# Square roots on ScalarE in place of GpSimd's powers, and ten weight units moved out of the group stage

## The chip, the cores and the metric

The kernel runs on one core of a Trainium2 chip. A core has five engines that run their own instruction streams in order and meet only through semaphores: TensorE (PE in the profile: matrix products and transposes, into the eight PSUM banks), VectorE (DVE), ScalarE (ACT), GpSimd (POOL) and SyncE (SP, which here only issues DMA transfers). The metric is the device time of one execution in microseconds (us); lower is better.

## The reference, cut to what matters

The input is a batch of 32 audio clips of 125 frames with 64 features. A convolution with 9 taps turns each into 117 tokens of 128 features; a decayed linear attention and a mixture of experts follow, with a layer norm ahead of each of the two.

```python
def _layernorm(x, axis=-1, eps=1e-05):
    m = jnp.mean(x, axis=axis, keepdims=True)
    v = jnp.var(x, axis=axis, keepdims=True)
    return (x - m) / jnp.sqrt(v + eps)

h = tok(x)          # conv, scaled by the window's norm, tanh, + bias, relu
h = h + attn(_layernorm(h))      # k, v, q; decayed sum over earlier tokens; Wo
h = h + moe(_layernorm(h))       # top 2 of 8 experts by xt @ gate_w.T, softmax of the two

def kan_linear(x, base_w, spline_w, scaler, grid):
    base = jax.nn.silu(x) @ base_w.T
    sb = b_splines(x, grid)      # 8 cubic B-splines of each feature
    spline = jnp.einsum('nic,oic->no', sb, spline_w * scaler[..., None])
    return base + spline

def expert_ffn(...):             # 128 -> 256 twice, product, 256 -> 128
    h1 = kan_linear(x, b1, s1, c1, gh)
    h2 = kan_linear(x, b2, s2, c2, gh)
    return kan_linear(h1 * h2, b3, s3, c3, gf)
```

The change touches two things in it: `sqrt(v + eps)` of the two layer norms, and `spline_w * scaler`, the product of each spline weight with its scaler, which does not depend on the tokens.

## The kernel before, in words

**Group stage.** The 32 clips are taken in 8 groups of 4. A program of ten steps (`for it in range(NSTEP)`) is written out for every engine; step `it` holds the convolution's end and the first layer norm of group `it`, the attention of group `it-1`, and the routing of group `it-2`. The order inside a step is the order of the calls at the end of the file, and each engine follows it strictly.

The first layer norm of a group runs like this. DVE takes mean and variance (`bn_stats`, `bn_aggr` in `dve_moments1`, L733) and adds eps (L738); POOL raises that to the power -0.5 (`pool_rstd1`, L624); DVE forms -mean times that (`dve_shift1`, L748); ACT applies both to the four clips (`act_xn`, L532). PE then transposes the result (L395), ACT copies it out of PSUM (L544), and PE makes k, q (L406, L411), v (L424) and the scores (L435); in the steps that have one, the next group's convolution (L381) stands in four parts between them. DVE takes v (L772), the router's logits of the group before (L844) and the masked scores `am` (L783), and goes on to the next group's moments. From one `shift1` to the next is one turn of this loop, and the second layer norm (L821 eps, L635 power, L759 shift, L575 applied) runs beside it, one step behind.

POOL also sends the routed rows: for each group eight indirect DMAs (L652) scatter the tokens to the list of their expert. POOL's order in a step is: second power, the eight scatters of the group before, first power.

**Weight units.** The 48 blocks of spline weights (6 for each of 8 experts) are read into 12 slots of SBUF, multiplied by their scaler by DVE (one instruction of 128x1024 elements, L347, a unit) and, but for the first expert's six, stored again to DRAM by SP. Five units are done in each step: four near its start, one at its end (`WPS = 5`).

**Between the stages** DVE computes tables that say which rows and which expert each tile has (L1311 to L1348). SP writes eight pad blocks (L945), waits for the last scatters and loads the first rows of tokens (L952).

**Tile stage.** 66 tiles of 128 routed tokens. For each tile ACT and DVE build the spline features of the input (`cubes_in`, L1359, L1361, L1353), PE does the hidden layers (72 matmul instructions, L1048), DVE and ACT build the features of the product (ending in `right_mid`, L1432), PE does the last layer three tiles later (36, L1060), and POOL adds the rows to the output. DVE's `cubes_in` of tile t+1 waits until the hidden layers of tile t-1 have been read (L1353). SP loads the six weight blocks again where a tile begins a new expert. The first tiles are written out, the rest run in a loop of two tiles.

Of the kernel before, what the change touches and what calls it, by code (L numbers as in the profile page):

```python
# [7 lines left out]
ACT = mybir.ActivationFunctionType  # L8
# [27 lines left out]
WPS = 5  # L36
# [9 lines left out]
assert NT % 2 == 0 and NG % 2 == 0  # L46
# [4 lines left out]
for _name, _n in (("ident", D), ("decay", S), ("before", S), ("ones", D), ("expert", NE),  # L51
                  ("dump", 1), ("token", B), ("tile", NT + 1), ("half", B), ("minushalf", GB),
                  ("band", S), ("b_tok", D), ("b_v", S), ("b_o", D), ("region", NE)):
    _cols[_name] = (_at, _at + _n)
    _at += _n
# [3 lines left out]
def constants():  # L59
# [18 lines left out]
    put("minushalf", np.full((D, GB), -0.5))  # L78
# [4 lines left out]
def audio_tower(nc, xtok, x2, wconv, wattn, battn, wgate, wraw, wbase, consts, out):  # L83
    with ExitStack() as ctx:
# [56 lines left out]
        wsq = sb("wsq", [S, B])  # L141
        wnorm = sb("wnorm", [S, B])
# [10 lines left out]
        ve1 = [sb(f"ve1{p}", [S, GB]) for p in range(2)]  # L153
# [11 lines left out]
        ve2 = [sb(f"ve2{p}", [S, GB]) for p in range(2)]  # L165
# [44 lines left out]
        def tokens(b, n):  # L210
# [26 lines left out]
            "hb_ready", "stats1", "aggr1", "var1", "rstd1_ready", "shift1_ready", "xn_ready", "xnT_done", "xnT_ready",  # L237
            "q_done", "k_done", "v_done", "qT_ready", "kT_ready", "v_ready", "scores_done", "am_ready", "o_done", "h2_ready", "stats2", "aggr2", "var2", "rstd2_ready", "shift2_ready",
# [77 lines left out]

        def sp_weights(sp, it):

            for n in range(it * WPS, min(it * WPS + WPS, NWB)):
                sp_unit(sp, n)  # L320
# [27 lines left out]

        def dve_weight(dve, it, i):

            if it * WPS + i < NWB:
                dve_unit(dve, it * WPS + i)

# [168 lines left out]

        def act_xn(act, g):
# [91 lines left out]

        def pool_rstd1(pool, g):

            if not 0 <= g < NG:
                return
            p = g % 2  # L620
            pool.wait_ge(s["var1"], g + 1)
            if due(g - 1):
                pool.wait_ge(s["xn_ready"], g - 1)
# [3 lines left out]
        def pool_rstd2(pool, g):  # L627

            if not 0 <= g < NG:
                return  # L630
            p = g % 2
            pool.wait_ge(s["var2"], g + 1)
            if due(g - 1):
                pool.wait_ge(s["x2_ready"], g - 1)
            pool.tensor_tensor(rstd2[p][:], ve2[p][:], const("minushalf", S), ALU.pow  # L635
                               ).then_inc(s["rstd2_ready"], 1)
# [88 lines left out]
        def dve_moments1(dve, g):  # L725
# [9 lines left out]
            dve.wait_ge(s["aggr1"], g + 1)  # L735
            if due(g - 1):
                dve.wait_ge(s["rstd1_ready"], g - 1)
            nc.vector.tensor_scalar(ve1[p][:], mv1[p][:, :, 1], EPS_LN, None, ALU.add).then_inc(s["var1"], 1)  # L738

        def dve_shift1(dve, g):  # L740
# [4 lines left out]
            dve.wait_ge(s["rstd1_ready"], g + 1)  # L745
            if due(g - 1):
                dve.wait_ge(s["xn_ready"], g - 1)
            nc.vector.scalar_tensor_tensor(shift1[p][:], mv1[p][:, :, 0], -1.0, rstd1[p][:], ALU.mult, ALU.mult  # L748
                                           ).then_inc(s["shift1_ready"], 1)

        def dve_shift2(dve, g):
# [4 lines left out]
            dve.wait_ge(s["rstd2_ready"], g + 1)  # L756
            if due(g - 1):
                dve.wait_ge(s["x2_ready"], g - 1)
            nc.vector.scalar_tensor_tensor(shift2[p][:], mv2[p][:, :, 0], -1.0, rstd2[p][:], ALU.mult, ALU.mult  # L759
# [48 lines left out]
        def dve_moments2(dve, g):  # L808
# [9 lines left out]
            dve.wait_ge(s["aggr2"], g + 1)  # L818
            if due(g - 1):
                dve.wait_ge(s["rstd2_ready"], g - 1)  # L820
# [713 lines left out]
```

## Time and profile before

| | |
|---|---|
| runs | 1021.89 us median of 3 (1018.93 to 1023.76) |
| the profiled execution | 1024.15 us, of which span 1022.5 us |
| PE busy, share of the span | 941.8 us, 92% |
| PE weight loads | 914.7 us, 89% |
| DVE | 856.2 us, 84% |
| ACT | 628.7 us, 61% |
| POOL | 265.8 us, 26% |
| chain that ended last | PE 84%, DVE 5%, POOL 4%, issue 3%, DMA 2%, ACT 1% |

The span runs from the first to the last instruction of the profiled execution. The chain that ended last is followed back from the last instruction, at each step to what released it. An engine's share is an average over the group stage, the gap between the stages and the tile stage, which have different limits; the first matmul of the first tile stands at 194.56 us.

### The profile page before, as it was taken

How to read it: one execution, taken by the hardware profiler on the slowest of the kernel's cores; microseconds unless marked ns; L12 is line 12 of the kernel's file. 1: busy time of each engine (PE TensorE's matmuls, PEld its weight loads, DVE VectorE, ACT ScalarE, POOL GpSimd, SP SyncE). 2: the span in 40 equal slices, each digit the busy share in tenths (PEclk: the TensorE clock that was granted, in tenths of full speed). 3: DMA queues.
4: the chain of work that ended last, by engine and by line, in shares of the span. 5: the costliest groups of instructions: out<-in, count | busy, mean ns of one | idle time of the engine just before them, and what ended most of it. 6: DMA issues, size and time to landing. Idle time of an engine off the chain costs nothing.

```text
span 1022.5 us, 26670 instructions
## 1 busy us (share of the span) xinstructions
PE 941.8 (92%) x7970; PEld 914.7 (89%) x7970; DVE 856.2 (84%) x1813; ACT 628.7 (61%) x1467; POOL 265.8 (26%) x221
## 2 busy tenths in 40 slices
PE   6888863499999999999999999999999999999985
PEld 5676743499999999999999999999999999999974
DVE  3888887389888888888888888888888888888954
ACT  1334341486766677777776667777777666777731
POOL 2157777101112212121112212111111121212113
PEclk9797966599999999999999999999999999999999
DMA  8999995221000100000015685200000001000001
GB/s 330 368 369 374 374 377 203 71 85 32 11 11 10 12 12 10 13 10 10 10 23 182 212 254 167 57 13 10 10 10 10 10 10 12 11 11 12 6 3 11
DMA packets 57223, 95.36 MB, mean 93 GB/s; under 512 B 9256, under 2 KB 38920, under 8 KB 57064
## 3 DMA queue, kind: packets, MB, share of 16 engines
q1 hardware_dynamic: 42440, 86.56, 24.1%
q0 software_dynamic: 14752, 8.44, 6.1%
q8 instruction: 13, 0.21, 0.1%
q14 instruction: 18, 0.15, 0.0%
HBM read 267.40 MB, written 32.82 MB: 294 GB/s over the span
## 4 chain that ended last, share of the span: by engine, by line
PE 84%; DVE 5%; POOL 4%; issue 3%; DMA 2%; ACT 1%; SPq 0%; DVEq 0%; POOLq 0%
PE bank L1048 51%; PE bank L1060 26%; POOL routed L652 4%; PE bank L381 2%; PE bank L406 1%; DMA xs<-x 1%; PE bank L1037 1%; PE bank L411 1%; DMA wg<-wgate 1%; ACT xn L532 1%; PE bank L476 1%; PE bank L424 0%; DVE feat_mid L1432 0%; PE bank L435 0%; DVE feat_mid L1426 0%
## 5 line engine op out<-in xcount | busy, mean ns | idle before, releaser
L1048 PE MATMUL bank<-feat_in,wb 128*128 128x128 f32 x4752 | 544.0, 276 | 4.2 <-DVE feat_in L1386 4.2
L1048 PEld LDWEIGHTS bank<-feat_in,wb 128*128 128x128 f32 x4752 | 538.6, 193 | 4.4 <-DVE feat_in L1386 4.4
L1060 PE MATMUL bank<-wb,feat_mid 128*128 128x128 f32 x2376 | 278.4, 276 | 11.0 <-DVE feat_mid L1432 11.0
L1060 PEld LDWEIGHTS bank<-wb,feat_mid 128*128 128x128 f32 x2376 | 272.4, 193 | 11.8 <-DVE feat_mid L1432 11.8
L1233 POOL DMA_INDIRECT out<-ye,tag x66 | 124.4, 1885 | 485.6 <-ACT ye L1169 451.8
L1142 ACT ACTIVATE g<-bank 128x256 f32<-128x256 f32 x66 | 25.3, 384 | 229.8 <-PE bank L1048 229.8
L1426 DVE SCALAR_TENSOR_TENSOR feat_mid<-u_mid,p_mid 128x256 f32<-128x256 f32 x264 | 94.6, 421 | 2.3
L1110 ACT ACTIVATE dist_mid<-u_mid 128x256 f32<-128x256 f32 x264 | 87.5, 405 | 1.4 <-DVE u_mid L1394 1.4
L1241 POOL DMA_DIRECT2D tag<-routed x66 | 37.3, 566 | 187.1 <-DMA out<-ye,tag 176.0
L652 POOL DMA_INDIRECT routed<-rows,pos x64 | 79.9, 1248 | 22.8 <-issue 22.8
L1353 DVE SCALAR_TENSOR_TENSOR feat_in<-th_in,u_in 128x128 f32<-128x128 f32 x66 | 19.3, 292 | 74.1 <-PE bank L1048 74.1
L1412 DVE TENSOR_TENSOR a_mid<-a_mid,m_mid 128x1024 f32<-128x1024 f32 x66 | 80.7, 1223 | 0.5 <-ACT a_mid L1160 0.5
L1420 DVE SCALAR_TENSOR_TENSOR p_mid<-a_mid,z_mid 128x1024 f32<-128x1024 f32 x66 | 80.7, 1222 | 0.2
L1432 DVE TENSOR_TENSOR feat_mid<-p_mid,feat_mid 128x1024 f32<-128x1024 f32 x66 | 80.6, 1221 | 0.0
L1414 DVE SCALAR_TENSOR_TENSOR z_mid<-z_mid,m_mid 128x1024 f32<-128x1024 f32 x66 | 80.5, 1219 | 0.0
L1160 ACT ACTIVATE a_mid<-m_mid 128x1024 f32<-128x1024 f32 x66 | 69.2, 1049 | 8.2 <-DVE m_mid L1406 8.1
L1162 ACT ACTIVATE z_mid<-m_mid 128x1024 f32<-128x1024 f32 x66 | 69.1, 1047 | 0.0
L1153 ACT ACTIVATE dist_mid<-dist_mid 128x1024 f32<-128x1024 f32 x66 | 68.9, 1044 | 0.0
L381 PE MATMUL bank<-wc,xs 128*117 128x128 f32 (+1 forms) x320 | 53.9, 313 | 11.1 <-DMA wg<-wgate 10.1
L1110 ACT ACTIVATE dist_in<-u_in 128x128 f32<-128x128 f32 x264 | 60.0, 297 | 4.4
L381 PEld LDWEIGHTS bank<-wc,xs 128*117 128x117 f32 (+1 forms) x320 | 45.3, 205 | 16.8 <-DMA wg<-wgate 10.1
L1380 DVE SCALAR_TENSOR_TENSOR feat_in<-u_in,p_in 128x128 f32<-128x128 f32 x264 | 58.9, 287 | 0.1
(134 smaller groups left out, 958.7 us busy)
## 6 DMA issues: line engine op xcount, KB each, us to landing
wb<-w_scaled SPq DMA_DIRECT2D x390, 512.0 KB
wst<-wraw SPq DMA_DIRECT2D x48, 576.0 KB, 7.9
wb<-wbase SPq DMA_DIRECT2D x396, 64.0 KB
w_scaled<-wst SPq DMA_DIRECT2D x42, 512.0 KB, 8.1
xr<-routed SPq DMA_DIRECT2D x66, 64.0 KB, 1.8
xs<-x SPq DMA_DIRECT2D x8, 250.0 KB, 6.3
out<-h SPq DMA_DIRECT2D x8, 234.0 KB
tag<-routed POOLq DMA_DIRECT2D x66, 1.0 KB, 2.0
```

Of the source, the lines that this page charges most:

```text
L381: mm = pe.matmul(conv_ps[p][:, b, :], xs[p][0:n, b * L + 2 * j:b * L + 2 * j + S], wc[0:n, j * D:(j + 1) * D], start=(j == 0), stop=(j == ...
L652: pool.indirect_dma_start(routed, bass.IndirectOffsetOnAxis(pos[g % 3][:, i:i + 1], 0), rows[g % 3][:, i // TOPK, i % TOPK, :], None).then ...
L1048: mm = pe.matmul(hid_ps[p][k // 2][:, k % 2, :], wb[k][:, c, :], feat_in[p][:, c, :], start=(c == 0), stop=(c == KC - 1))
L1060: mm = pe.matmul(y_ps[p], feat_mid[p][:, c, f, :], wb[4 + f][:, c, :], start=(f == 0 and c == 0), stop=(f == 1 and c == KC - 1))
L1110: a = nc.scalar.activation(dist[:, i], u[:], ACT.Abs, scale=2.0 / H_GRID, bias=1.0 / H_GRID - (i + 1))
L1160: nc.scalar.activation(a2_mid[:], m_mid[:], ACT.Square, scale=ROOT_HALF, bias=2 * ROOT_HALF).then_inc(s["a2_mid_ready"], 1)
L1233: pool.indirect_dma_start(out, bass.IndirectOffsetOnAxis(tag[p][:, 1:2].bitcast(I32), 0), ye[p][:], None, compute_op=ALU.add).then_inc(s[" ...
L1412: nc.vector.tensor_tensor(a2_mid[:], a2_mid[:], m_mid[:], ALU.mult).then_inc(s["x_mid_ready"], 1)
L1414: nc.vector.scalar_tensor_tensor(z2_mid[:], z2_mid[:], -1.0, m_mid[:], ALU.mult, ALU.mult).then_inc(s["y_mid_ready"], 1)
L1420: nc.vector.scalar_tensor_tensor(p_mid[:], a2_mid[:], 2.0 / 3.0, z2_mid[:], ALU.add, ALU.min).then_inc(s["p_mid_ready"], 1)
L1426: a = nc.vector.scalar_tensor_tensor(feat_mid[p][:, i], u_mid[p][:], left_of(i), p_mid[:, i], ALU.is_lt, ALU.mult)
L1432: nc.vector.tensor_tensor(feat_mid[p][:, NP:NB], p_mid[:], feat_mid[p][:, 0:NP], ALU.subtract).then_inc(s["feat_mid_ready"], 1)
```

## The change

The two powers leave POOL. ACT takes the square root of variance + eps (`act_sd1`, `act_sd2`), and DVE takes its reciprocal at the head of `dve_shift1` and `dve_shift2`; the two additions of eps leave DVE. `Sqrt` and `Tanh` are in different tables of ACT, so that each of the steps 0 to 8 now loads two tables: an activation of one column into a buffer that nobody reads (`act_table`) fixes where.

The units per step become 5, 5, 4, 4, 4, 3, 3, 3, 4, 3 (38 in all). Units 38 to 41 are done by DVE after the last scatters have landed and ahead of tile 0; units 42 to 47 follow tiles 0 (two), 1, 3, 4 and 5. SP stores them behind the loads that it issues there. DVE's loop over tiles begins two tiles later.

```diff
-WPS = 5
+UNITS_OF = (5, 5, 4, 4, 4, 3, 3, 3, 4, 3)
+LATE = 38
+BEFORE = tuple(range(LATE, LATE + 4))
+BESIDE = {0: (42, 43), 1: (44,), 3: (45,), 4: (46,), 5: (47,)}
...
+        def act_sd1(act, g):
...
+            act.wait_ge(s["aggr1"], g + 1)
...
+            nc.scalar.activation(sd1[p][:], mv1[p][:, :, 1], ACT.Sqrt, bias=EPS_LN).then_inc(s["sd1_ready"], 1)
...
+        def act_table(act, at, f):
+
+
+            nc.scalar.activation(unread[:, at:at + 1], const("ones", S)[:, 0:1], f)
...
-            pool.tensor_tensor(rstd1[p][:], ve1[p][:], const("minushalf", S), ALU.pow
-                               ).then_inc(s["rstd1_ready"], 1)
...
-            nc.vector.tensor_scalar(ve1[p][:], mv1[p][:, :, 1], EPS_LN, None, ALU.add).then_inc(s["var1"], 1)
...
+            dve.wait_ge(s["sd1_ready"], g + 1)
+            if due(g - 1):
+                dve.wait_ge(s["xn_ready"], g - 1)
+            nc.vector.reciprocal(rstd1[p][:], sd1[p][:]).then_inc(s["rstd1_ready"], 1)
             dve.wait_ge(s["rstd1_ready"], g + 1)
...
+            def late_store(n):
+                sp.wait_ge(s["w_scaled_by_dve"], n + 1)
+                sp.dma_start(w_scaled[n], wst[n % SLOTS][:, 0:BLK]).then_inc(w_stored[n % SLOTS], 16)
+
+            for n in BEFORE:
+                late_store(n)
...
                     first_blocks(t)
+                    for n in BESIDE.get(t - 1, ()):
+                        late_store(n)
...
-                act_xn(act, it)
+                if it <= NG:
+                    act_table(act, 2 * it, ACT.Sqrt)
+                    act_sd1(act, it)
+                    act_xn(act, it)
+                    act_sd2(act, it - 1)
+                    act_table(act, 2 * it + 1, ACT.Tanh)
...
             for it in range(NSTEP):
-                pool_rstd2(pool, it - 2)
                 pool_rows(pool, it - 3, 0, GB * TOPK)
-                pool_rstd1(pool, it)
...
-                for i in range(4 if it > 0 else 2):
-                    dve_weight(dve, it, i)
+                ahead = units_of(it)[:2] if it == 0 else units_of(it)[:-1]
+                for n in ahead:
+                    dve_unit(dve, n)
...
+                if isinstance(t, int):
+                    for n in BESIDE.get(t, ()):
+                        dve_unit(dve, n)
+
+
+            for g in range(NG - 3, NG):
+                dve.wait_ge(rows_sent[g % 3], all_sent(g))
+            for n in BEFORE:
+                dve_unit(dve, n)
```

Where this moves instructions, three places. First ScalarE at the end of step 3, from the copy of the routed rows of group 1 to the next step's first activations; `xn` is the normalised group, `sd` a standard deviation, `xnT` the copy of the transposed group. Before:

```order
L585 ACTIVATE rows1<-rows1 117x4x128
L532 ACTIVATE xn1<-h1,shift11,rstd11 117x128 x4
L544 ACTIVATE xnT1<-bank2 128x468
L575 ACTIVATE rows2<-h20,shift20,rstd20 117x128 x4
L519 ACTIVATE y0<-bank0,wscale 117x128 x4
```

And now:

```order
L617 ACTIVATE rows1<-rows1 117x4x128
L553 ACT_TABLE_LOAD
L553 ACTIVATE unread<-cst 117x1
L537 ACTIVATE sd11<-mv11 117x4
L564 ACTIVATE xn1<-h1,shift11,rstd11 117x128 x4
L548 ACTIVATE sd20<-mv20 117x4
L553 ACT_TABLE_LOAD
L553 ACTIVATE unread<-cst 117x1
L576 ACTIVATE xnT1<-bank2 128x468
L607 ACTIVATE rows2<-h20,shift20,rstd20 117x128 x4
L524 ACTIVATE y0<-bank0,wscale 117x128 x4
```

The first table load stands where ACT waits for `shift1` anyway; the second stands between `xn` and the copy `xnT`, on which PE's k waits.

Second VectorE in the same step, from the moments of group 3 to those of group 2. Before:

```order
L733 BN_AGGR mv11<-st11 117x2 x4
L738 TENSOR_SCALAR ve11<-mv11 117x4
L796 TENSOR_TENSOR h20<-bank4,hb0 117x512
L805 BN_STATS st20<-h20 117x6 x4
L748 SCALAR_TENSOR_TENSOR shift11<-mv11,rstd11 117x4
L816 BN_AGGR mv20<-st20 117x2 x4
L821 TENSOR_SCALAR ve20<-mv20 117x4
```

And now:

```order
L743 BN_AGGR mv11<-st11 117x2 x4
L806 TENSOR_TENSOR h20<-bank4,hb0 117x512
L815 BN_STATS st20<-h20 117x6 x4
L754 RECIPROCAL rstd11<-sd11 117x4
L756 SCALAR_TENSOR_TENSOR shift11<-mv11,rstd11 117x4
L826 BN_AGGR mv20<-st20 117x2 x4
```

The two additions (`ve`) are gone and the reciprocal stands right ahead of the shift that uses it.

Third VectorE between the tables and the second tile, with the units in their new places (`wst`):

```order
L1367 TENSOR_TENSOR tile_new<-eidx 1x66
L357 TENSOR_TENSOR wst<-wst 128x1024 x4
L1378 TENSOR_TENSOR a_in<-a_in,z_in 128x512
L1380 TENSOR_TENSOR z_in<-z_in 128x512
L1372 SCALAR_TENSOR_TENSOR feat_in<-th_in,u_in 128x128
```

Before, the row of `tile_new` (L1348) is followed at once by `a_in` (L1359); the four units now stand between them.

## Rows read from the trace of the kernel before

**Rows 1.** Busy times, granted clock (PEclk), DMA share, GB/s: one stretch of the tile stage.

```profile
194.56:1000.00 805.44, 798.87 (x7109) 798.44 (x7110) 704.31 (x1299) 557.22 (x1296) 153.08 (x125) 0.99 0.17 41
```

**Rows 2.** The chain that ended last, between the stages: start, length, what.

```profile
181.72 2.46 DMA routed<-rows,pos
```

**Rows 3.** What DVE waited for, 43 to 160 us: total, times, longest.

```profile
DVE lg L844 <- PE bank L476: 4.5, 3, 1.5
DVE shift L748 <- POOL rstd L624: 3.7, 3, 1.3
```

**Rows 4.** Busy times, PEclk, by turns of the loop, from shift1 to shift1.

```profile
59.70:76.05 16.35, 13.72 (x101) 11.57 (x100) 14.52 (x57) 7.13 (x18) 12.47 (x10) 1.00 0.95 349
76.05:93.84 17.79, 15.89 (x94) 12.81 (x95) 14.75 (x55) 7.35 (x18) 12.61 (x10) 0.81 1.02 380
93.84:111.48 17.64, 16.15 (x100) 13.23 (x99) 14.76 (x56) 7.31 (x18) 12.59 (x10) 0.81 1.01 378
111.48:127.84 16.36, 13.39 (x98) 11.25 (x97) 14.52 (x57) 7.13 (x18) 12.60 (x10) 1.00 1.02 364
127.84:144.08 16.24, 10.58 (x56) 7.83 (x56) 14.58 (x55) 7.13 (x18) 12.60 (x10) 0.74 1.03 386
```

**Rows 5.** PE's instructions in time: start, length, line, count, [idle before <-releaser].

```profile
61.60 0.62 PE L395 MATMUL bank<-cst,xn 117*128 117x117 f32 x4 [1.39 <-ACT xn L532]
...
63.43 1.05 PE L406 MATMUL bank<-xnT,wa 128*128 128x468 f32 x2
...
68.59 1.05 PE L435 MATMUL bank<-qT,kT 128*117 128x117 f32 x8
...
77.95 1.04 PE L395 MATMUL bank<-cst,xn 117*128 117x117 f32 x4 [3.13 <-ACT xn L532]
...
95.72 1.04 PE L395 MATMUL bank<-cst,xn 117*128 117x117 f32 x4 [1.49 <-ACT xn L532]
...
99.11 1.93 PE L406 MATMUL bank<-xnT,wa 128*128 128x468 f32 x2
...
131.42 1.93 PE L406 MATMUL bank<-xnT,wa 128*128 128x468 f32 x2 [0.65 <-ACT xnT L544]
```

**Rows 6.** DVE in time, the turn from 59.72 to 76.05.

```profile
69.89 0.63 DVE L783 TENSOR_TENSOR am<-bank,cst 117x468 f32<-117x468 f32 x1
...
76.05 0.16 DVE L748 SCALAR_TENSOR_TENSOR shift<-mv,rstd 117x4 f32<-117x4 f32 x1 [1.34 <-POOL rstd L624]
...
77.08 0.18 DVE L898 RECIPROCAL rows<-e 117x4 f32<-117x4 f32 x1
```

**Rows 7.** DVE's groups by line, 43.5 to 160 us: the units.

```profile
L347 DVE TENSOR_TENSOR wst<-wst 128x1024 f32<-128x1024 f32 x36 | 42.1, 1220 | 0.0
```

**Rows 8.** ACT in time: the only table load, and one step.

```profile
5.85 1.28 ACT L504 ACT_TABLE_LOAD   x1 [5.85 <-DMA xt<-xtok]
...
59.90 1.65 ACT L532 ACTIVATE xn<-h,shift,rstd 117x128 f32<-117x128 f32 x4 [3.35 <-DVE shift L748]
62.25 0.56 ACT L544 ACTIVATE xnT<-bank 128x468 f32<-128x468 f32 x1 [0.71 <-PE bank L395]
...
70.62 0.20 ACT L606 ACTIVATE e<-dlg 117x4 f32<-117x4 f32 x1 [3.23 <-DVE dlg L863]
```

**Rows 9.** SP's queue in time: the eight pad blocks.

```profile
172.99 8.23 SPq L945 DMA_DIRECT2D routed<-padrow  x8
```

**Rows 10.** DVE in time, ahead of tile 0 and in the tile stage.

```profile
190.75 0.69 DVE L1359 TENSOR_TENSOR a_in<-a_in,z_in 128x512 f32<-128x512 f32 x1 [10.27 <-ACT a_in L1134]
...
205.77 0.29 DVE L1353 SCALAR_TENSOR_TENSOR feat_in<-th_in,u_in 128x128 f32<-128x128 f32 x1 [6.29 <-PE bank L1048]
...
244.75 1.22 DVE L1432 TENSOR_TENSOR feat_mid<-p_mid,feat_mid 128x1024 f32<-128x1024 f32 x1
...
248.24 0.29 DVE L1353 SCALAR_TENSOR_TENSOR feat_in<-th_in,u_in 128x128 f32<-128x128 f32 x1 [1.07 <-PE bank L1048]
```

**Rows 11.** PE in time: a last layer in the tile stage.

```profile
248.15 4.18 PE L1060 MATMUL bank<-wb,feat_mid 128*128 128x128 f32 x36
```

More of the change, by code:

```diff
@@ L45 @@
 ROOT_SIXTH = 6.0 ** -0.5
-assert NT % 2 == 0 and NG % 2 == 0
+BEFORE = tuple(range(LATE, LATE + 4))
+BESIDE = {0: (42, 43), 1: (44,), 3: (45,), 4: (46,), 5: (47,)}
+assert NT % 2 == 0 and NG % 2 == 0 and sum(UNITS_OF) == LATE
 _cols = {}
@@ L51 @@
 for _name, _n in (("ident", D), ("decay", S), ("before", S), ("ones", D), ("expert", NE),
-                  ("dump", 1), ("token", B), ("tile", NT + 1), ("half", B), ("minushalf", GB),
+                  ("dump", 1), ("token", B), ("tile", NT + 1), ("half", B),
                   ("band", S), ("b_tok", D), ("b_v", S), ("b_o", D), ("region", NE)):
@@ L152, in audio_tower @@
         mv1 = [sb(f"mv1{p}", [S, GB, 2]) for p in range(2)]
-        ve1 = [sb(f"ve1{p}", [S, GB]) for p in range(2)]
+        sd1 = [sb(f"sd1{p}", [S, GB]) for p in range(2)]
         rstd1 = [sb(f"rstd1{p}", [S, GB]) for p in range(2)]
@@ L164, in audio_tower @@
         mv2 = [sb(f"mv2{p}", [S, GB, 2]) for p in range(2)]
-        ve2 = [sb(f"ve2{p}", [S, GB]) for p in range(2)]
+        sd2 = [sb(f"sd2{p}", [S, GB]) for p in range(2)]
         rstd2 = [sb(f"rstd2{p}", [S, GB]) for p in range(2)]
@@ L315, in sp_unit, with units_of @@
             sp_raw(sp, n + AHEAD)
+        def units_of(it):
+            at = sum(UNITS_OF[:it])
+            return range(at, at + UNITS_OF[it])
         def sp_weights(sp, it):
-            for n in range(it * WPS, min(it * WPS + WPS, NWB)):
+            for n in units_of(it):
                 sp_unit(sp, n)
@@ L521, in act_tanh, with act_sd2 @@
             a.then_inc(s["tanh_done"], 1)
+        def act_sd1(act, g):
+            if not 0 <= g < NG:
+                return
+            p = g % 2
+            act.wait_ge(s["aggr1"], g + 1)
+            if due(g - 1):
+                act.wait_ge(s["rstd1_ready"], g - 1)
+            nc.scalar.activation(sd1[p][:], mv1[p][:, :, 1], ACT.Sqrt, bias=EPS_LN).then_inc(s["sd1_ready"], 1)
+        def act_sd2(act, g):
+            if not 0 <= g < NG:
+                return
+            p = g % 2
+            act.wait_ge(s["aggr2"], g + 1)
+            if due(g - 1):
+                act.wait_ge(s["rstd2_ready"], g - 1)
+            nc.scalar.activation(sd2[p][:], mv2[p][:, :, 1], ACT.Sqrt, bias=EPS_LN).then_inc(s["sd2_ready"], 1)
+        def act_table(act, at, f):
+            nc.scalar.activation(unread[:, at:at + 1], const("ones", S)[:, 0:1], f)
         def act_xn(act, g):
@@ L755, in dve_shift2 @@
             p = g % 2
-            dve.wait_ge(s["rstd2_ready"], g + 1)
+            dve.wait_ge(s["sd2_ready"], g + 1)
             if due(g - 1):
                 dve.wait_ge(s["x2_ready"], g - 1)
+            nc.vector.reciprocal(rstd2[p][:], sd2[p][:]).then_inc(s["rstd2_ready"], 1)
+            dve.wait_ge(s["rstd2_ready"], g + 1)
             nc.vector.scalar_tensor_tensor(shift2[p][:], mv2[p][:, :, 0], -1.0, rstd2[p][:], ALU.mult, ALU.mult
@@ L1297, in _ @@
                 dve_hb(dve, it)
-                for i in range(4 if it > 0 else 2, 5):
-                    dve_weight(dve, it, i)
+                for n in units_of(it)[len(ahead):]:
+                    dve_unit(dve, n)
             done = [0]
@@ L1463, in _ @@
             tile_step(0, 0)
-            for t in range(1, 4):
+            for t in range(1, 6):
                 tile_step(t, t % 2)
-            with dve.Fori(2, NT // 2 - 1) as j:
+            with dve.Fori(3, NT // 2 - 1) as j:
                 tile_step(j * 2, 0)
```

35 lines of the change are left out of this document (5 added, 30 removed).

## The prediction

> **What bounds the kernel now.** I read the busy times by stretch first. In the tile stage PE is busy for 798.87 of 805.44 us at a granted clock of 0.99 [rows 1]: nothing that DVE, ACT or POOL do less of there can shorten it, and it can only be delayed. So the change must earn its time before the first matmul of the first tile, and it only moves the end as far as it moves that point.
>
> The chain of waits tells what sets that point: it goes through the last scatter of routed rows, which begins at 181.72 and lands 2.46 us later, at 184.18 [rows 2]. The scatters of the last group wait for its places, and these for the turns of the group loop. So the question is how long a turn is, from one `shift1` to the next.
>
> The waits of DVE show two releasers there: GpSimd's power ahead of `shift1` (3.7 us in three of the turns) and PE's logits (4.5 us in three others) [rows 3]. The turns fall into two kinds [rows 4]. Two of the four full ones take 16.35 and 16.36 us at a clock of 1.00, that is 2.4 GHz throughout; two take 17.79 and 17.64 us at 0.81, part of the turn at 1.2 GHz. In the long kind k begins 3.39 us after the transposes (95.72 to 99.11), in the short kind 1.83 us after them (61.60 to 63.43) [rows 5].
>
> In a short turn POOL is last: its first power stands behind eight scatters, and `shift1` waits 1.34 us for it [rows 6]. In a long turn POOL is done in time and PE is last. DVE is busy for 14.5 to 14.8 us in both kinds [rows 4], five units of 1.22 us among them [rows 7]; it is the bound in neither.
>
> **The change part by part.** *Powers off POOL.* A short turn loses its wait: 16.33 - 1.34 = 14.99 us from 59.72 to 74.71 [rows 6]. With a unit less, `am` no longer starts late on DVE (69.89) but when PE's scores end, at about 69.5 (PE's next matmuls start 0.89 after 68.59) [rows 5, 6]: 0.4 us less, 14.6. In a long turn nothing goes, since nobody waited for POOL there.
>
> *Square root and reciprocal.* A root of 117x4 on ACT is like the row of `e`, 0.20 us, and it runs while DVE still does `h2` and its statistics. The reciprocal (0.18 [rows 6]) is new on the path to the shift; the addition of eps leaves the same path. I set +0.05 for a turn, with bounds of -0.2 and +0.3.
>
> *Two table loads in a step.* The trace has one load, of 1.28 us, ahead of everything else [rows 8]. The load of Sqrt falls into the 3.35 us that ACT waits for `shift1` [rows 8] and costs nothing. The load of Tanh does not: behind it stand `xnT`, the second layer norm's rows, the next tanh, and PE's k waits for `xnT`. In the short turn `xn` ends at 61.55; the second root, the load and the activation that nobody reads add 0.20 + 1.28 + 0.20, so that `xnT` starts at about 63.2 in place of 62.25 and ends at 63.8 [rows 8]. PE fills the time until 63.43 with a part of the convolution [rows 5], so 0.4 us shows. In a long turn the transposes begin at 95.72, as `xn` ends; 1.68 later `xnT` starts and ends at 97.9, 1.2 us ahead of k at 99.11 [rows 5]: nothing shows. In the turn without convolution PE already waits 0.65 us for `xnT` [rows 5]; there the load moves `xnT` by 0.55 us, and all of that shows. What a load costs from its start to the next use is bounded by the row from below (1.28 us, since the engine is held), and from above by the same place: the next activation begins at 10.04, 4.19 us after the load's start, and waits for data, so any tail up to that is hidden there. I take 1.28, the row itself; the upper end, 2.9 us more at each return to Tanh, would show nearly whole in short turns and for about 1.7 us in long ones, some +14 us over the stage.
>
> The Trainium skill speaks against this change here: "ScalarE: Activation LUTs", section "What ACT_TABLE_LOAD costs", puts about 1.28 us on the load, as the row does, and 1.38 us of drain on top, 2.66 us for a switch. No row here shows that tail. By that figure the stage would end as in the second rival below.
>
> *Units moved.* Ten units (12.2 us of DVE) leave the steps from step 2 on, but the turns there wait for PE or POOL, not for DVE. Beyond the 0.4 us above they buy only more waiting, so I price the rest at zero; if DVE were the bound, a turn would gain up to 2.4 us.
>
> **Turns summed.** Short: 14.6 + 0.4 + 0.05 = 15.1. Long: 17.7 + 0.05 = 17.75. Which kind a turn is depends on the clock. After the wait for POOL had left PE idle for 3.13 us the clock was at the lower level; after 1.39 us it was at the upper, after 1.49 us at the lower again [rows 5]. Without the POOL wait the idle time would be about 1.5 us in every turn, where the rows stand on both sides, so I take two short and two long: 65.7 against 68.1 us in the four turns from 59.7 to 127.84 [rows 4]: -2.4. All short would be -7.7, all long +2.9.
>
> The rest of the stage: the turn without convolution (16.24 us [rows 4]) loses about 1.0 us of POOL wait (3.7 less two times 1.34) and gains 0.55 + 0.15: -0.3. The last step has the exposed Tanh load too, and a reciprocal on the way to the second shift, with no POOL wait to give back: +0.7. The two turns ahead of 59.7 have no wait for POOL worth naming; I give them the reciprocal (+0.2) and the reciprocal with a part of the Tanh load (+0.3). The sum is -1.5 us.
>
> *Between the stages.* The last unit of the stage now stands ahead of the tables and holds the pad blocks back by 1.1 us on top of the 0.7. They are issued within 8.23 us from 172.99 [rows 9], so that the last would go out at 183.0 in place of 181.2, and the last scatter would land at about 184.9; so that is level with it, and I put 0. Units 38 to 41 take 4 x 1.22 = 4.9 us from 184.2, to 189.1; DVE stands idle until 190.75 for ACT's first square [rows 10], so they are hidden with 1.6 us to spare. Their stores go out behind the row loads of tiles 0 to 2. If that cover were gone they would cost up to 4.9.
>
> *Beside the tiles.* The two units behind tile 0 fall into the 6.29 us that DVE waits there [rows 10]. Behind tiles 3 to 5 DVE waits 1.07 us a tile for PE [rows 10], and a unit is 0.15 us longer, on one tile more where DVE has not caught up. The last product of the middle features ends at 245.97 (244.75 + 1.22) and PE takes it at 248.15 [rows 10, 11]: 2.2 us of slack, so it is 0; without the slack it is at most 3 x 1.2.
>
> So the profiled execution of 1024.15 us would come to 1022.6. It lies 2.3 us above the median of the runs shown; from the median, 1021.89, the same sum gives 1020.4, which I forecast, with a range of its own of 1015 to 1026 from the ends with all turns short and all long.
>
> **The rivals.** *The clock stays up.* With POOL off the path PE idles less ahead of each turn; if every turn runs at 2.4 GHz, the four full ones give -7.7 and the last two about -2 each (k at 1.05 in place of 1.93, q likewise [rows 5]): -11 in all, 1011 us. For it: two turns of rows 4 at 1.00. Against it: the fall after only 1.49 us of idle [rows 5], and no convolution to fill PE in the last two.
>
> *The way back to Tanh costs two loads' time, not one.* Its place is ACT, between `xn` and `xnT`; the price is 1.28 us more for each of nine returns, 2.56 in all. Short turns become 16.4, long ones 17.85: 68.5 against 68.1, +0.4; the turn before them +1.6, the one without convolution +1.0, the last step +2.0, the first +0.2. Sum +5.2, 1027 us, slower. It decides from about 0.3 us of tail on, where the gain of 1.5 is used up. For it: nothing in the trace excludes a tail behind the one load. Against it: no row shows it. The section of the Trainium skill named above, with its 2.66 us for a switch, would make this rival the forecast.
>
> *DVE becomes the bound beside the tiles.* Units 45 to 47 exceed DVE's 1.07 us of slack; if `feat_mid` comes late to PE, 3.6 us go, 1024 us. Against it: the 2.2 us of slack [rows 10, 11].
>
> **How the numbers follow.** Forecast 0.60, clock up 0.15, dear switch 0.17, DVE beside the tiles 0.08. A measurement of this kernel tells about 0.5%, 5.1 us, from no change: below 1016.8 is faster, above 1027.0 slower. Faster: 0.14 of the clock case and 0.08 of the forecast's low end, 0.22. Slower: 0.10 of the dear switch, 0.02 each of the other two, 0.14. The rest, 0.64, is same. The range reaches to 1014 and 1029, which leaves out the outer part of the clock case and the far end of the switch.
>
> **What would show it.** `shift1` follows the statistics on DVE with no wait for a root; POOL's scatters start at the places. On ACT `xnT` starts about 1.7 us after `xn` ends, not 0.7; if it is near 3.0, the second rival holds. Turns fall near 15.1 or 17.75 with the granted clock telling which; DVE's wait for logits grows. The first tile's first matmul stands about 1.5 us earlier than 194.56 and the tiles follow each other as closely as before. I am wrong if the turns shrink with the number of units (then DVE was the bound), if PE waits for `feat_mid` in tiles 4 to 6, or if `a_in` of tile 0 waits for DVE's units.

## The result, and the profile after

The changed kernel takes 1015.03 us, median of 6 executions (1014.53 to 1016.44), the kernel before 1022.6 us beside it (median of 6): a ratio of 0.9935, 95% interval 0.9921 to 0.9949. The change saves 7.6 us where 1.5 us were forecast. The time lies inside the range of 1015 to 1026 us by 0.03 us. That low end stood for four short turns, of which one came, so that the range holds it is in part luck. It is on the other side of the half per cent that was to tell faster from the same.

By the two profiled executions (1015.31 us, span 1013.5, against 1024.15, span 1022.5) the gain lies here:

| stretch | before | after | difference | forecast |
|---|---|---|---|---|
| start to the first `shift1` | 26.32 | 25.70 | -0.6 | 0 |
| first two turns | 33.40 | 29.32 | -4.1 | +0.5 |
| four full turns [rows 4] | 68.1 | 63.5 | -4.6 | -2.4 |
| turn without convolution [rows 4] | 16.24 | 15.11 | -1.1 | -0.3 |
| last `shift1` to the first matmul of tile 0 | 50.48 | 52.49 | +2.0 | +0.7 |
| tile 0 to the end of the span | 827.94 | 827.38 | -0.6 | 0 |

The tile stage is what it was: the stretch that answers to [rows 1], of the same length, has PE busy for 799.10 of 805.44 us.

```profile
186.12:991.56 805.44, 799.10 (x7114) 798.25 (x7115) 710.92 (x1306) 557.23 (x1296) 152.30 (x125) 0.99 0.19 45
```

The turns of the loop after the change, from one `shift1` to the next, answer to [rows 4]; the columns are the same (length, busy time of PE, PEld, DVE, ACT, POOL, granted clock, DMA share, GB/s):

```profile
25.70:40.19 14.49, 12.38 (x84) 9.79 (x82) 14.21 (x31) 7.61 (x16) 0.00 (x0) 1.00 1.04 402
40.19:55.02 14.83, 12.77 (x93) 10.78 (x93) 12.54 (x49) 10.18 (x24) 0.00 (x0) 1.00 1.03 414
55.02:71.22 16.20, 14.82 (x98) 12.10 (x98) 13.38 (x54) 10.35 (x24) 9.50 (x8) 0.89 0.93 333
71.22:86.08 14.86, 13.30 (x98) 11.19 (x98) 13.28 (x55) 10.19 (x24) 9.63 (x8) 1.00 0.93 319
86.08:102.29 16.21, 14.81 (x98) 12.30 (x98) 12.32 (x54) 10.35 (x24) 8.80 (x8) 0.89 1.02 370
102.29:118.52 16.23, 14.83 (x98) 11.96 (x98) 12.41 (x54) 10.29 (x24) 8.91 (x8) 0.89 0.76 258
118.52:133.63 15.11, 10.31 (x61) 7.58 (x60) 12.32 (x54) 10.30 (x24) 8.80 (x8) 0.86 0.76 253
```

There are two kinds again, but both are 1.4 to 1.5 us shorter: 14.86 us at a clock of 1.00 for 16.35, and 16.2 us at 0.89 for 17.7 at 0.81. The same view of the kernel before, for the first two turns:

```profile
26.32:43.46 17.14, 14.66 (x78) 11.02 (x76) 14.44 (x30) 4.55 (x11) 1.01 (x1) 0.80 1.04 405
43.46:59.72 16.26, 14.38 (x93) 11.53 (x94) 13.79 (x51) 7.24 (x18) 2.38 (x2) 0.90 0.95 349
```

These two ran partly at 1.2 GHz before and at 2.4 GHz throughout after.

PE in time, a turn of 14.83 us and the beginning of one of 16.20 us, answers to [rows 5]:

```profile
42.09 0.62 PE L400 MATMUL bank<-cst,xn 117*128 117x117 f32 x4 [2.37 <-ACT xn L564]
42.54 1.44 PE L386 MATMUL bank<-wc,xs 128*117 128x128 f32 x10
44.15 1.05 PE L411 MATMUL bank<-xnT,wa 128*128 128x468 f32 x2 [0.16 <-ACT xnT L576]
...
56.91 0.62 PE L400 MATMUL bank<-cst,xn 117*128 117x117 f32 x4 [1.38 <-ACT xn L564]
57.37 2.22 PE L386 MATMUL bank<-wc,xs 128*117 128x128 f32 x10
59.52 1.86 PE L411 MATMUL bank<-xnT,wa 128*128 128x468 f32 x2
```

The second group of rows begins like the first, at 2.4 GHz; the clock falls inside the convolution (2.22 us for 1.44), and k still runs low (1.86 for 1.05). In the long turns before, the transposes ran low too (1.04 for 0.62) [rows 5].

What DVE waited for from 43 to 160 us (total, times, longest), to be read against [rows 3]:

```profile
DVE lg L850 <- PE bank L481: 9.2, 6, 2.8
DVE v L782 <- PE bank L429: 6.3, 5, 2.9
DVE y L703 <- ACT y L524: 2.9, 4, 0.9
DVE am L793 <- PE bank L440: 1.7, 7, 0.2
```

No wait for POOL and none for the root is left; DVE waits for PE in nearly every turn.

### The profile page after: what moved, and what is told of

Same layout as the page of the kernel before. It is cut to its first block, busy times and chain, and to the rows that moved or that the text cites. A ratio compares the mean times of both kernels' runs of the same rounds, so it can differ in the third digit from the quotient of the medians.

```text
span 1013.5 us, 26691 instructions
## 1 busy us (share of the span) xinstructions
PE 935.7 (92%) x7970; PEld 910.1 (90%) x7970; DVE 855.0 (84%) x1813; ACT 656.5 (65%) x1519; POOL 239.2 (24%) x205
## 4 chain that ended last, share of the span: by engine, by line
PE 85%; DVE 7%; ACT 2%; issue 2%; DMA 2%; SPq 1%; POOL 0%; DVEq 0%; ACTq 0%; POOLq 0%
PE bank L1063 51%; PE bank L1075 26%; PE bank L386 2%; PE bank L411 1%; ACT xn L564 1%; PE bank L481 1%; PE bank L416 1%; PE bank L1052 1%; PE bank L429 1%; PE bank L440 1%; DVE st L732 1%; DVE st L815 1%; DMA wg<-wgate 1%; DVE wst L357 1%; DMA wb<-wbase 1%
## 5 line engine op out<-in xcount | busy, mean ns | idle before, releaser
L662 POOL DMA_INDIRECT routed<-rows,pos x64 | 71.2, 1113 | 80.9 <-issue 53.1
L386 PEld LDWEIGHTS bank<-wc,xs 128*117 128x117 f32 (+1 forms) x320 | 43.9, 200 | 16.3 <-DMA wg<-wgate 9.9
```

What stands on the lines that cost most here:

```text
L386: mm = pe.matmul(conv_ps[p][:, b, :], xs[p][0:n, b * L + 2 * j:b * L + 2 * j + S], wc[0:n, j * D:(j + 1) * D], start=(j == 0), stop=(j == ...
L662: pool.indirect_dma_start(routed, bass.IndirectOffsetOnAxis(pos[g % 3][:, i:i + 1], 0), rows[g % 3][:, i // TOPK, i % TOPK, :], None).then ...
```

## The experiments

All ratios are to the kernel before, run beside each kernel on the same chip, with 95% intervals.

### Root alone, and units alone

The first takes the root and its table loads, and leaves all units in the loop (its edit against the changed kernel, cut, follows); the second leaves the powers on GpSimd and moves the units.

```diff
-UNITS_OF = (5, 5, 4, 4, 4, 3, 3, 3, 4, 3)
+UNITS_OF = (5,) * 9 + (3,)
...
-BEFORE = tuple(range(LATE, LATE + 4))
-BESIDE = {0: (42, 43), 1: (44,), 3: (45,), 4: (46,), 5: (47,)}
+BEFORE = ()
+BESIDE = {}
...
```

> The square roots on ScalarE as in the changed kernel, but all 48 weight units scaled in the loop of ten steps as before (five in each of nine steps, three in the last). Theory W (VectorE's wait for GpSimd's power, and with it TensorE's idle time ahead of the transposes, 3.1 us before and 1.4 us after, was the price): nearly all of the gain is here; the turns that lasted 16.2 us after still have 2.8 us of VectorE to spare and keep their length, those of 14.9 us held 13.3 us of VectorE and with a fifth unit of 1.22 us become 15 to 15.5 us. So about 2 us of the 7.6 us are missing at most: ratio to before 0.993 to 0.996 (4 to 7 us faster). Theory U (the fewer units in a turn are what shortened it): the turns are 16.4 to 17.7 us again and the ratio is 0.998 to 1.001.

> The powers on GpSimd as before, but the weight units placed as in the changed kernel (three to five in a step, four after the last scatter, six beside tiles 0 to 5). Theory W: VectorE still waits for the power at every turn's start, TensorE is idle for 3.1 us ahead of the transposes in half of the turns; VectorE's shorter list only adds to its waits: ratio to before 0.998 to 1.001, turns of 16.3 to 17.8 us as before. Theory U: most of the gain is here: ratio 0.993 to 0.996, turns of 14.9 to 16.2 us.

Measured: root alone 0.9939 (0.992 to 0.9958), units alone 0.9991 (0.9976 to 1.0005). The root gives the whole gain, as far as these intervals tell; the units give nothing that can be measured, with the powers or without them. A turn with the root alone:

```profile
71.71:86.57 14.86, 13.27 (x98) 11.16 (x98) 14.32 (x56) 10.18 (x24) 10.10 (x8) 1.00 1.02 382
```

DVE has 14.32 us of work in a turn of 14.86 and it is still not the bound. I had expected up to 2 us to be missing there; none was. With the units alone there are still turns of the long kind:

```profile
89.65:107.34 17.69, 15.80 (x94) 12.82 (x95) 12.42 (x53) 7.24 (x18) 11.60 (x10) 0.81 0.93 327
```

### The clock: TensorE's idle time filled, and lengthened

"Fed" below means: filled with work that nobody reads. Five such matmuls a step (ten matmul instructions in the profile) are put where PE idles ahead of the transposes; in another run eight of them go into the kernel before; in a third the root is delayed.

```diff
+        def pe_feed(pe, n):
+            for _ in range(n):
+                pe.matmul(bank[2][:, 0:128], wa[:, 0:D], wa[:, D:2 * D], start=True, stop=True)
...
                 pe_places(pe, it - 2)
+                if 1 <= it <= NG:
+                    pe_feed(pe, 5)
```

> The changed kernel, with five matmuls of 128 columns that nobody reads put on TensorE in its idle 1.4 us between a step's places and the next step's transposes (some 1.1 us of work at 2.4 GHz), in steps 1 to 8; it adds work that the result does not need. If the clock that falls to 1.2 GHz after such idle time costs the 1.35 us by which a turn of 16.2 us is longer than one of 14.9 us: all turns are of 14.9 us, four turns of 63.5 us become about 59.5 us, and the kernel is 5 to 8 us faster than the changed one, ratio to before 0.986 to 0.989. If the turns are of 16.2 us for another reason (ScalarE's table load, a landing), or if so much work does not hold the clock: within 1 us of the changed kernel, ratio 0.992 to 0.995.

> The kernel before, GpSimd's powers and all, with eight matmuls of 128 columns that nobody reads (2.2 us at 2.4 GHz) put on TensorE between a step's places and the next step's transposes, in steps 1 to 8. Theory C (in the kernel before the wait for the power costs mainly through the clock that falls after 3.1 us of idle time): the turns of 17.7 us become 16.3 us like the others, 3 to 5 us faster than before, ratio 0.995 to 0.997; it does not reach the changed kernel, since VectorE's own list with the wait for the power holds a turn at 16.3 us. Theory D (the wait's own 1.3 us a turn is the whole price, clock or no clock): the turns stay where they are, ratio 0.999 to 1.002.

```diff
         def act_sd1(act, g):
...
             if due(g - 1):
                 act.wait_ge(s["rstd1_ready"], g - 1)
+            for i in range(2):
+                nc.scalar.activation(held_back[i][:], cst[0:S, 0:1100], ACT.Copy)
```

> The changed kernel with two copies of 1100 columns (some 1.15 us each by the 0.61 us that 512 columns take) put on ScalarE ahead of each group's root, so that the root comes 2.3 us later; the result does not need them. VectorE reaches the reciprocal 1.2 us after the root in the changed kernel, so it waits about 1.1 us in every turn, as it did for GpSimd's power in the short turns before. If such a wait costs only itself: the turns are 15.9 and 17.3 us, eight turns make 8 to 9 us more than the changed kernel, ratio to before 1.000 to 1.003. If the longer idle time of TensorE (2.5 us for 1.4) also makes the clock fall earlier or for longer: further 1.4 us in each turn at low clock, xnT at 1.04 us, turns of 18 us and more, ratio 1.005 to 1.010.

Measured: the changed kernel fed 0.9898 (0.9881 to 0.9916), the kernel before fed 0.9976 (0.9965 to 0.9986), the root delayed 1.0067 (1.0049 to 1.0084). A turn of each of the three, in this order (the columns as above):

```profile
71.59:86.43 14.84, 14.48 (x108) 12.29 (x108) 13.28 (x54) 10.18 (x24) 9.63 (x8) 1.00 1.01 364
```
```profile
89.58:105.83 16.25, 14.82 (x112) 12.71 (x111) 14.45 (x55) 7.13 (x18) 12.61 (x10) 1.00 1.02 365
```
```profile
61.05:78.11 17.06, 14.78 (x96) 12.52 (x96) 13.47 (x54) 12.34 (x26) 9.51 (x8) 0.90 0.79 281
```

With the idle time filled every full turn of the changed kernel is 14.85 us at 2.4 GHz, although PE has more to do. So the 16.2 us turns are longer by the clock alone, 1.35 us each. Filling the idle time of the kernel before brings its turns of 17.7 us down to 16.3 us, and no further: there DVE still waits for POOL, as in [rows 6].

```profile
89.58 0.16 DVE L753 SCALAR_TENSOR_TENSOR shift<-mv,rstd 117x4 f32<-117x4 f32 x1 [1.35 <-POOL rstd L629]
```

Between the two fed kernels stands the wait without any clock in it: 16.25 - 14.85 = 1.4 us a turn. The turns came as forecast, but both kernels gained a little less time than that (0.986 to 0.989 and 0.995 to 0.997 were forecast); why was not settled.

Delaying the root shows both prices on top of each other. DVE's reciprocal waits 0.79 us, PE idles 2.29 us for 1.40, and every full turn runs partly at 1.2 GHz, from the transposes on:

```profile
77.90 0.18 DVE L757 RECIPROCAL rstd<-sd 117x4 f32<-117x4 f32 x1 [0.79 <-ACT sd L540]
```
```profile
80.01 1.04 PE L401 MATMUL bank<-cst,xn 117*128 117x117 f32 x4 [2.29 <-ACT xn L567]
80.84 2.62 PE L387 MATMUL bank<-wc,xs 128*117 128x128 f32 x10
83.39 1.05 PE L412 MATMUL bank<-xnT,wa 128*128 128x468 f32 x2
```

17.06 = 14.85 + 0.89 for the delay (PE's idle time, 2.29 for 1.40) + 1.32 for the clock (k begins 3.38 us after the transposes, for 2.06 in the turn at 2.4 GHz above). The ratio is inside what the second theory gave; of its details the transposes at 1.04 us came and the turns of 18 us and more did not. No turn became 15.7 us, as the delay alone would make one of 14.85: with the longer idle time every full turn is of the kind with the low clock, but the low clock costs no more in it, and k is at 2.4 GHz again.

### The table loads

Two runs: the kernel before with the two dummy functions added, the powers left on GpSimd; and the changed kernel with the dummy Tanh behind the copy of the transposes.

```diff
...
+                    act_table(act, 2 * it, ACT.Sqrt)
                 act_xn(act, it)
...
+                    act_table(act, 2 * it + 1, ACT.Tanh)
```

> The kernel before with the two dummy functions of the changed one added on ScalarE (a Sqrt ahead of each group's xn, a Tanh behind it), so two table loads in each of steps 0 to 8, while the powers stay on GpSimd: this measures the price of the table switches alone. If a switch costs its load of 1.28 us and no more and the cover is as worked out (0 in turns at low clock, 0.3 to 0.4 us in the others, 1 to 1.4 us in the two turns without a convolution): 1 to 4 us slower than before, ratio 1.001 to 1.004. If each switch also drains ScalarE for as long again: 5 us or more slower, ratio from 1.005.

```diff
                 act_xnT(act, it - 1)
+                if it > 0:
+                    act_table(act, 2 * it - 1, ACT.Tanh)
...
-                    act_table(act, 2 * it + 1, ACT.Tanh)
```

> The changed kernel, with the dummy Tanh that brings ScalarE's table back moved from ahead of the copy of the transposes (xnT) to right behind it, so that the 1.28 us load stands beside TensorE's k and q. If the load delays only what waits for that copy (0.16 us in the turns of 14.9 us, 1.0 to 1.4 us in the two turns without a convolution, nothing elsewhere): 2 to 3 us faster than the changed kernel, ratio to before 0.990 to 0.992. If the load only moves from ahead of the copy to ahead of the copies of k and q, for which TensorE's scores wait: no change against the changed kernel, 0.993 to 0.995.

Measured: the loads alone 1.000 (0.999 to 1.001), a little below the 1.001 to 1.004 of the theory without a tail; the late Tanh 0.9958 (0.9944 to 0.9972), not the 2 to 3 us faster than the changed kernel that it might have been, and by intervals that just overlap rather slower. Eighteen switches cost nothing that can be measured in the kernel before. ACT in time in the changed kernel, where [rows 8] had one load only:

```profile
55.21 1.65 ACT L564 ACTIVATE xn<-h,shift,rstd 117x128 f32<-117x128 f32 x4 [1.55 <-DVE shift L756]
56.77 0.19 ACT L548 ACTIVATE sd<-mv 117x4 f32<-117x4 f32 x1
56.97 1.28 ACT L553 ACT_TABLE_LOAD   x1
58.27 0.20 ACT L553 ACTIVATE unread<-cst 117x1 f32<-117x1 f32 x1
58.38 0.54 ACT L576 ACTIVATE xnT<-bank 128x468 f32<-128x468 f32 x1
```

The next activation starts 1.30 us after the load's start and takes its usual 0.20. So a switch holds ACT for its 1.28 us and leaves no tail. The Trainium skill, "ScalarE: Activation LUTs", section "What ACT_TABLE_LOAD costs", adds 1.38 us of drain to the load; this trace agrees with the load and not with the drain, and the measurement decides.

One thing that is worse with the late Tanh shows in a turn at 2.4 GHz of that run, first ACT, then PE:

```profile
75.95 0.56 ACT L576 ACTIVATE xnT<-bank 128x468 f32<-128x468 f32 x1 [0.61 <-PE bank L400]
76.53 1.28 ACT L553 ACT_TABLE_LOAD   x1
77.83 0.20 ACT L553 ACTIVATE unread<-cst 117x1 f32<-117x1 f32 x1
77.93 1.63 ACT L607 ACTIVATE rows<-h,shift,rstd 117x128 f32<-117x128 f32 x4
```
```profile
79.62 0.62 PE L466 MATMUL bank<-cst,rows 117*128 117x117 f32 x4 [0.66 <-ACT rows L607]
```

Ahead of the copy, half of the load lies in the 0.61 us that ACT waits for PE's transposes anyway. Behind it all of it delays `rows`, and PE waits 0.66 us for them: that turn takes 15.49 us for 14.86. Neither of my two theories had `rows` as the one that comes late. But this run has one such turn only; its three others, at a clock of 0.89 to 0.90, take 16.2 to 16.3 us as in the changed kernel. The larger part of what its profile has more lies in the first two turns, 16.05 and 16.10 us at 0.89 for 14.49 and 14.83 at 1.00, and what lowered the clock there is not shown.

### The last steps, and a kernel that beats both

> The changed kernel with one edit: the third unit of the last step, which stands behind the last group's positions and ahead of the numbers of the pads, is put with the other two ahead of that step's work. If this unit of 1.15 us and SyncE's store and load behind it are what gave back 2.0 us between the last shift and tile 0 (52.5 us for 50.5 before): that stretch is 51 us or less, 1 to 2 us faster than the changed kernel, ratio to before 0.991 to 0.993. If the four units behind the last scatter are the price: the stretch stays at 52.5 us and the ratio at 0.993 to 0.995.

> The changed kernel with TensorE fed as in the run before (five unread matmuls a step), the dummy Tanh behind the copy of the transposes, and the units of the last two steps (two each) all ahead of VectorE's waits instead of one behind them, so that the last group's shift and the pads are not held up by a unit of 1.22 us each. If the clock is held, the late Tanh now brings the 1.4 us that k waits in the two turns without a convolution, and the two units up to 2.4 us of the last steps: 3 to 5 us faster than with the feeding alone, ratio to before 0.985 to 0.987. If the pads and scatters of the last group give the gap ahead of tile 0 its length anyway, 1 us or less: 0.988 to 0.990.

> The changed kernel fed in steps 1 to 8 as before (Tanh where the change has it), and fed on in the last three steps, where no convolution is left: five unread matmuls behind the transposes of steps 7 and 8, ten and twelve at the ends of these steps, six behind the last logits; and the units of the last two steps, two each, ahead of those steps' work. If the low clock is the price there too (k, q and v of step 8 take 5.6 us, 3.0 us at 2.4 GHz): the stretch from the last shift to the first matmul of tile 0 falls from 52.5 us to 47 to 50 us, 3 to 5 us faster than the feeding of the idle time alone, ratio to before 0.984 to 0.987. If scatters and pads give that stretch its length: 1 us or less, ratio 0.988 to 0.990.

> The run fed throughout, with one number changed: five unread matmuls in place of ten at the end of step 7. There the ten ran at 1.2 GHz, took 4.61 us and ended 2.9 us after the moment at which the last transposes could have started by the usual 1.9 us from shift to transposes. If that is what they cost: the stretch from the last shift to tile 0 falls from 49.8 us to 47 to 48.5 us, and the ratio from 0.9887 to 0.985 to 0.988. If the five let the clock fall for longer behind them (k and q of the last group at 1.9 and 1.8 us again): the stretch is 50 us or more and the ratio 0.988 to 0.991.

> The root on ScalarE with all 48 units in the loop as before the change, and TensorE fed in steps 1 to 8. VectorE then has 14.4 us of work in each turn. If the moved units buy nothing even where the clock stays up: turns of 14.9 us, ratio 0.986 to 0.990. If they are what lets the turns be that short: turns of 15.2 us or more, ratio from 0.991.

| kernel | ratio | interval | last `shift1` to tile 0, us |
|---|---|---|---|
| changed | 0.9935 | 0.9921 to 0.9949 | 52.5 |
| root alone | 0.9939 | 0.992 to 0.9958 | 50.5 |
| last unit ahead | 0.9954 | 0.9938 to 0.997 | 51.0 |
| fed | 0.9898 | 0.9881 to 0.9916 | 52.5 |
| fed, late Tanh, last units ahead | 0.9942 | 0.9926 to 0.9957 | 50.3 |
| root alone, fed | 0.9918 | 0.9901 to 0.9935 | 51.3 |
| fed throughout, last units ahead | 0.9887 | 0.9869 to 0.9905 | 49.8 |
| the same with five for ten | 0.9884 | 0.9867 to 0.99 | 49.0 |

The edit of the first is one line, the others put the pieces together:

```diff
-                ahead = units_of(it)[:2] if it == 0 else units_of(it)[:-1]
+                ahead = units_of(it)[:2] if it == 0 else units_of(it)[:-1] if it < NSTEP - 1 else units_of(it)
```

In the changed kernel the queue of SyncE shows what the last unit holds up: its store and the load behind it come ahead of the pads.

```profile
163.09 0.33 SPq L319 DMA_DIRECT2D w_scaled<-wst  x1
163.46 0.43 SPq L312 DMA_DIRECT2D wst<-wraw  x1
165.52 8.27 SPq L951 DMA_DIRECT2D routed<-padrow  x8
```

The chain that ended last now goes through the last pad; the last scatter had begun on POOL 1.5 us ahead of it, where in [rows 2] the scatter was last. The chain (start, length, what), and POOL in time:

```profile
173.46 2.30 DMA routed<-padrow
```
```profile
171.91 0.97 POOL L662 DMA_INDIRECT routed<-rows,pos  x1 [0.31 <-issue]
```

With the unit moved ahead, the chain of that run goes through the last scatter again:

```profile
173.16 2.46 DMA routed<-rows,pos
```

The stretch shrank by 1.5 us as expected, but the time did not follow: this profiled execution had one turn of 17.32 us, with the transposes at 1.2 GHz after an idle time of no more than 1.39 us.

```profile
73.71 1.04 PE L400 MATMUL bank<-cst,xn 117*128 117x117 f32 x4 [1.39 <-ACT xn L564]
```

One such turn costs more than the 1.5 us (2.5 over 14.85), and its executions lie between 1014.68 and 1020.06 us, so the gain is shown in the trace and not in the time. The run with the late Tanh and the filling misses both its forecasts (0.985 to 0.987, or 0.988 to 0.990). With the clock held the late Tanh shows in every full turn: PE waits 0.66 us for `rows`, and the turns, all at 1.00, take 15.5 us for 14.85. The first turn, 17.84 us at 0.81, adds to that in the profiled execution.

```profile
58.36:73.85 15.49, 14.65 (x108) 12.23 (x108) 13.40 (x54) 10.29 (x24) 9.50 (x8) 1.00 0.84 294
```

With the Tanh back in its place and the last three steps fed as well, the kernel takes 1009.06 us, 1.1% less than the kernel before and, as the intervals lie apart, less than the changed one; that it is faster than the fed kernel is not shown, as their intervals overlap. Its forecast was 0.984 to 0.987, a little too good, though the last stretch fell to 49.8 us as forecast. The ten matmuls at the end of step 7 (twenty instructions) ran at 1.2 GHz and held up the transposes behind them:

```profile
130.23 4.61 PE L508 MATMUL bank<-wa 128*128 128x128 f32 x20
134.64 0.99 PE L400 MATMUL bank<-cst,xn 117*128 117x117 f32 x4
136.69 0.95 PE L411 MATMUL bank<-xnT,wa 128*128 128x468 f32 x2
```

With five the transposes start as soon as `xn` is there, but the clock is low in them and behind them:

```profile
130.65 1.04 PE L400 MATMUL bank<-cst,xn 117*128 117x117 f32 x4 [2.19 <-ACT xn L569]
131.49 2.36 PE L508 MATMUL bank<-wa 128*128 128x128 f32 x10
133.64 1.77 PE L411 MATMUL bank<-xnT,wa 128*128 128x468 f32 x2
```

One pays with work, the other with the clock, and the medians are the same, 1009.06 us. The ratio is that of the second theory; the stretch of 49.0 us lies between the two. That it is 0.7 us shorter does not show in the end: in the profiled executions the tile stage takes 1.7 us more (828.3 for 826.6), for a reason that was not looked for.

Root alone and fed has turns of 14.84 to 14.86 us with 14.3 us of DVE in them, so the moved units buy nothing in the turns even there; its ratio misses the forecast of 0.986 to 0.990, and its interval overlaps that of the fed kernel.

## Why the prediction was right or wrong

**What bounds.** Right: the tile stage did not move, and the gain lies ahead of the first matmul of tile 0.

**Short turns.** The main term was right: 15.1 us were forecast, 14.86 measured, and the wait for POOL was the price there (with the clock held in both kernels, 16.25 against 14.85 us). Two smaller terms were not, and cancelled: 0.4 us less for the one unit taken out, 0.4 more for the Tanh load. k starts 0.25 us later after the shift than before (75.18 - 71.22 for 63.43 - 59.72), and `am` starts no earlier after the shift, 10.22 us in the changed kernel (81.44 - 71.22), 10.17 before (69.89 - 59.72), and 10.22 with the root alone and all five units (81.93 - 71.71):

```profile
81.44 0.65 DVE L793 TENSOR_TENSOR am<-bank,cst 117x468 f32<-117x468 f32 x1 [0.24 <-PE bank L440]
```
```profile
81.93 0.64 DVE L793 TENSOR_TENSOR am<-bank,cst 117x468 f32<-117x468 f32 x1
```

The rest of the turn, from `am` to the shift, is 0.18 us shorter than before without its wait for POOL, where +0.05 was set.

**Long turns.** This step failed. I wrote that in a long turn "nothing goes, since nobody waited for POOL there", and kept 17.75 us; measured were 16.2 us, in three of the four. The wait was indeed not there, but the long turn's surplus was no constant of PE's. It was the time at 1.2 GHz: in the turn of 17.64 us the transposes, the convolution, k and a part of q ran low [rows 5], some 2.8 us in all (0.42, 1.18, 0.88, 0.32 over the durations at 2.4 GHz). After the change the spell at 1.2 GHz begins later and covers a part of the convolution and k (in one turn also of q), 1.35 us of the turn. It was no accident of one profile: with the root alone and with the last unit ahead, four of the five turns with a low clock took 16.2 to 16.3 us, one 17.32. Why it begins later is not shown. At the forecast lengths one short and three long turns would have been 68.4 us; they were 63.5.

**Two and two.** Also missed: one short and three long turns came, which alone costs 2.65 us against the forecast. So the four turns add up as -2.4 forecast, +2.65 for one more long turn, -4.6 for three shorter long turns and -0.24 for the short one: -4.6.

**First two turns.** Missed by 4.6 us: +0.5 was forecast, -4.1 came. No scatter runs yet, so POOL delays nothing there; the kernel before ran them at 0.80 and 0.90 of the clock. That is only partly the change's: with the powers on GpSimd and the loads added the first of them takes 14.45 us as well, and the two kernels that are fed throughout, the same program up to the end of step 7, have 15.81 us at 0.89 and 14.49 at 1.00 there. This may be part of why the profiles differ by 8.8 us and the medians by 7.6.

**Turn without convolution, last step.** The Tanh load moved k by 0.4 us, where 0.55 was forecast: k starts 3.96 us after the shift (122.47 - 118.51) for 3.58 (131.42 - 127.84). Its wait for `xnT` grew by more, from 0.65 to 1.44 us, as the transposes ran at 2.4 GHz and were done sooner. The turn is 1.1 us shorter all the same, so its POOL wait and clock gave 1.5 us where I had set 1. The last step gave back 2.0 us where 0.7 was set. The 0.7 was right in number for the scatters: the last one begins 38.3 us after the last `shift1` (171.91 - 133.62) and began 37.6 us after it before (181.72 - 144.08). That its terms were right is not shown: with the root alone, the same loads and the same reciprocal it begins 37.0 us after (170.72 - 133.70), and in that run PE was back at 2.4 GHz sooner (v takes 1.04 us there for 1.76). The pads were the missed term. I called them level with the last scatter by the moment at which they are issued, left out that they land 2.30 us later, and did not count the store and the load of 0.33 and 0.43 us that the unit's place puts ahead of them in SyncE's queue. The last pad lands 42.1 us after the last `shift1` (175.76 - 133.62), where the scatter would have by the forecast at 40.8 (184.9 - 144.08): the 1.3 us between 0.7 and 2.0. The run with that unit ahead gives 1.5 of the 2.0 us back.

**Root, reciprocal, loads.** Right: `xnT` starts 1.5 us after `xn` ends (1.7 forecast), k waits 0.16 us for it in a turn at 2.4 GHz (0.4 forecast), and the Sqrt load shows nowhere.

**Units.** Right but for the 0.4 us above, and shown by both runs that separate them: zero in the turns. Before tile 0 they are hidden, DVE waits for ACT's square after them:

```profile
175.55 4.63 DVE L357 TENSOR_TENSOR wst<-wst 128x1024 f32<-128x1024 f32 x4 [4.01 <-DMA routed<-rows,pos]
182.30 0.69 DVE L1378 TENSOR_TENSOR a_in<-a_in,z_in 128x512 f32<-128x512 f32 x1 [2.12 <-ACT a_in L1154]
```

The spare time is 2.1 us where 1.6 was worked out.

**The rivals.** The dear switch fell, by the row behind the load and by the run with the loads alone. DVE as the bound beside the tiles did not come: 827.38 us for 827.94. "The clock stays up" did not come either in the changed kernel, but it was the right mechanism at a chance of 0.15: in the run that holds the clock up the four full turns fall from 68.1 to 59.4 us, where the rival gave -7.7. That this run also reaches 1011.05 us, the 1011 us of the rival, is luck: the 2 us each that the rival took from the last two turns did not come (16.24 to 15.06 us, and 50.5 to 52.5).

What stays open is when a spell at 1.2 GHz comes and how long it lasts. After 1.4 to 1.5 us of idle time the traces show none, one that costs 1.35 us, and ones of 2.5 us and more (17.32 us with the last unit ahead, and the turn of 17.64 us before [rows 4, 5]); after 2.29 us, with the root delayed, one of 1.3 us in every full turn; and after 2.37 us, in the second turn of the changed kernel shown above, none. So the length of the idle time alone does not decide. What picks among them was not settled.

## What to carry to other kernels

A turn that is long because the clock fell has no length of its own: ask which idle time the fall follows, and price a wait that leads to it at the wait and the slow stretch behind it, in this kernel 1.4 us and, in most of the turns that have one, 1.35 us. Where two kinds of turns differ in the granted clock alone, filling the idle time with work that nobody reads is a cheap test, and here it also gave the largest gain on top of the change. And a load or a switch is best put where its engine waits anyway: moving it off the path of one reader put it onto the path of the next.

## What the runs showed of the hardware that was not expected

More work made the kernel faster: 80 matmul instructions that nobody reads (8050 for 7970) took the changed kernel from 1015.03 to 1011.05 us, since with PE's idle time ahead of the transposes cut from 1.40 to 0.20 us all four full turns had a granted clock of 1.00, where three of them had 0.89. Nor was it expected that the same 1.4 us of idle time is followed by a spell at 1.2 GHz in one turn and by none in the next.
